# A two-layer graph network on one core: outer loops written out, first statistics moved, and a low part put between two residual sums

## The edit

Four things are changed. TensorE's loop over the first three row blocks is written out, with the loop over seven heads kept in each. The loops of TensorE, VectorE and ScalarE in the projection are written out; in ScalarE's order the high parts of the last pair of an eight-tile turn now come behind the transposed copy and the normalisation of later tiles, as they do everywhere else, where they came ahead of them. The variances of the first chunk go from group 1 of the last round to group 7 of the round before, the square root from group 2 to group 5 on ScalarE, and the coefficients from group 4 to group 5. Last, in the first tile of each chunk the subtraction `h1_rest` goes from behind both residual sums to between them, and in the very first chunk ahead of both.

```diff
@@ -893,7 +893,7 @@
                     if r == 0:
                         for n in LATE.get(g, ()):
                             fused_out(act, n)
-                    if r == R - 1 and g == 2:
+                    if r == R - 1 and g == 5:
                         root1(act, 0)
                     if r < (NB - 1) * H and g >= NG - 2:
                         build(r, g - (NG - 2))
@@ -1008,9 +1008,9 @@
                     degrees(dve)
                 if R - 5 <= r < R - 1 and g == NG - 2:
                     residual(dve, 0, 0, 0, r - (R - 5))
-                if r == R - 1 and g == 1:
+                if r == R - 2 and g == NG - 1:
                     variances(dve, 0)
-                if r == R - 1 and g == 4:
+                if r == R - 1 and g == 5:
                     coefficients1(dve, 0, 0)
             h1_rest(dve, 0, 0)
             h1_rest(dve, 1, 1)
@@ -1057,10 +1057,10 @@
             pe.wait_ge(fused_copied, 2 * NF)
             pe.wait_ge(w_low, 2 * FC)
             pe.wait_ge(val_ready, NT)
-            with pe.Fori(0, NB - 1) as b:
+            for b in range(NB - 1):
                 head(b * H, VP + 1, True)
                 with pe.Fori(1, H) as h:
-                    head(b * H + h, VP, True)
+                    head(h + b * H, VP, True)
             head((NB - 1) * H, VP + 1, False)
             with pe.Fori(1, H) as h:
                 head(h + (NB - 1) * H, VP, False)
@@ -1222,12 +1222,17 @@
 
                 for k in range(KC):
                     p = c * KC + k
+                    if first and k == 0:
+                        h1_rest(dve, p + 2, k)
                     if ahead and k < KC // 2:
                         residual(dve, c + 1, bp + e, 1 - e, 2 * k)
+                    if k == 0 and not first:
+                        h1_rest(dve, p + 2, k)
+                    if ahead and k < KC // 2:
                         residual(dve, c + 1, bp + e, 1 - e, 2 * k + 1)
                     if ahead and k == KC // 2 - 1:
                         variances(dve, c + 1)
-                    if ahead or k < KC - 2:
+                    if k > 0 and (ahead or k < KC - 2):
                         h1_rest(dve, p + 2, k)
                     if ahead and k == KC // 2 - 1:
                         coefficients1(dve, c + 1, 1 - e)
@@ -1242,7 +1247,7 @@
             dve.wait_ge(deg_ready, 6)
             tiles(0, 0, 0, True, True)
             tiles(1, 0, 1, False, True)
-            with dve.Fori(1, NPAIR - 1) as bp:
+            for bp in range(1, NPAIR - 1):
                 tiles(bp * 2, bp, 0, False, True)
                 tiles(bp * 2 + 1, bp, 1, False, True)
             tiles(NC - 2, NPAIR - 1, 0, False, True)
@@ -1278,34 +1283,28 @@
                     dst = gt[:, bass.ds(q, 1), k0:k1].rearrange("p o k s f -> p (o k) s f")
                     nc.scalar.activation(dst[:, :, 0, :], src, ACT.Copy).then_inc(th_ready, 1)
 
-            def tiles(bp, first, last):
-                p0, q0 = bp * PAIR, bp * KC
-                for i in range(PAIR):
-
-                    if i == KC // 2:
-                        root1(act, bp * 2 + 1)
-                    if i == KC + KC // 2 and not last:
-                        root1(act, bp * 2 + 2)
-                    if i > 0:
-                        products_out(p0 + i - 1, q0 + (i - 1) // 2, i - 1, first and i <= 4)
-                    if i < PAIR - 1 or not last:
-                        transposed(p0 + i + 1, i + 1)
-                    if i < PAIR - 2 or not last:
-                        normalise1(act, p0 + i + 2, bp * 2 + (i + 2) // KC, (i + 2) % PAIR)
-                    if first and i == 2:
-                        act.wait_ge(o_out, R * 16)
-                    if i % 2 == 0 and i > 0:
-                        highs(q0 + i // 2 - 1, i - 1, 0, 3)
-                if last:
-                    highs(q0 + KC - 1, PAIR - 1, 0, 1)
-                products_out(p0 + PAIR - 1, q0 + KC - 1, PAIR - 1, False)
-                highs(q0 + KC - 1, PAIR - 1, 1 if last else 0, 3)
+            def tile(p):
+
+                i = p % PAIR
+                if p % KC == KC // 2 and p // KC + 1 < NC:
+                    root1(act, p // KC + 1)
+                if p > 0:
+                    products_out(p - 1, (p - 1) // 2, i - 1, p <= 4)
+                if p < NT - 1:
+                    transposed(p + 1, i + 1)
+                if p < NT - 2:
+                    normalise1(act, p + 2, (p + 2) // KC, (p + 2) % PAIR)
+                if p == 2:
+                    act.wait_ge(o_out, R * 16)
+                if p % 2 == 0 and p > 0:
+                    highs(p // 2 - 1, i - 1, 0, 3)
 
             transposed(0, 0)
-            tiles(0, True, False)
-            with act.Fori(1, NPAIR - 1) as bp:
-                tiles(bp, False, False)
-            tiles(NPAIR - 1, False, True)
+            for p in range(NT):
+                tile(p)
+            highs(TH - 1, PAIR - 1, 0, 1)
+            products_out(NT - 1, TH - 1, PAIR - 1, False)
+            highs(TH - 1, PAIR - 1, 1, 3)
 
         def project_tensor(pe):
             def transposes(p, k):
@@ -1332,15 +1331,10 @@
             pe.wait_ge(stage_ready, 2 * NT)
             transposes(0, 0)
             pe.wait_ge(acc_ready, (R + 1) * NBK)
-            with pe.Fori(0, NC - 1) as c:
-                for k in range(KC):
-                    transposes(c * KC + k + 1, k + 1)
-                    products(c * KC + k, k)
-            for k in range(KC):
-                p = (NC - 1) * KC + k
-                if k < KC - 1:
-                    transposes(p + 1, k + 1)
-                products(p, k)
+            for p in range(NT):
+                if p < NT - 1:
+                    transposes(p + 1, p + 1)
+                products(p, p)
 
 
         xs_ld = [sem(f"xs_ld{i}") for i in range(4)]
```

## The program it belongs to

```python
# layer 0: graph attention
h = relu(layernorm(x)) @ W.T                      # (N, 8, 64)
e = leaky_relu(e_src[:, None] + e_dst[None, :], 0.2)
alpha = softmax(where(adj > 0, e, -inf), axis=1)
x = x + einsum('ijh,jhd->ihd', alpha, h)
# layer 1: self part and mean over the neighbours
h = relu(layernorm(x))
agg = (adj > 0) @ h / maximum(deg, 1)
out = concat([h @ W_self + b_self, agg @ W_nb + b_nb]) @ W_comb + b_comb
x = x + relu(out)
```

## The kernel as it stood

| what | us |
|---|---|
| median of three runs | 1771.33 |
| profiled execution | 1770.67 |
| its span | 1768.7 |
| TensorE busy | 1701.2 (96%) |
| VectorE busy | 1517.8 (86%) |
| ScalarE busy | 1189.1 (67%) |
| TensorE, matmuls of the rounds (L1030) | 941.7 |
| TensorE, matmuls of the projection (L1327) | 170.8 |
| TensorE's waits for `h1_rest` in the projection (L1315 for L1124), 9 times | 7.1 |

### One profiled run, no edit

The page is one execution under the profiler, slowest core; times in us unless marked ns, Lnnn a source line. Parts: engine busy times, 40 slices in busy tenths (PEclk is TensorE's granted clock), DMA queues, the critical chain, the costliest instruction groups (busy, mean ns, idle before and its releaser), DMA issues.

```text
span 1768.7 us, 49582 instructions
## 1 busy us (share of the span) xinstructions
PE 1701.2 (96%) x21282; PEld 1319.3 (75%) x21282; DVE 1517.8 (86%) x1866; ACT 1189.1 (67%) x1463; POOL 51.2 (3%) x83
## 2 busy tenths in 40 slices
PE   5799999999999999999999999999999999999998
PEld 5544499999999999999999999974444444444443
DVE  7899699999999999999999999976665876667764
ACT  4644599999999999899999999867776100001100
POOL 0023100000000000000000000000000000000000
PEclk7799999999999999999999999999999999999999
DMA  8299475555565555755544653316555444444420
GB/s 289 52 346 381 161 267 166 182 165 182 158 242 182 157 175 167 273 166 182 161 139 141 226 148 88 106 56 199 166 163 142 134 117 103 105 119 119 113 71 30
DMA packets 191134, 289.12 MB, mean 163 GB/s; under 512 B 80384, under 2 KB 113664, under 8 KB 181824
## 3 DMA queue, kind: packets, MB, share of 16 engines
q1 hardware_dynamic: 172960, 244.62, 44.0%
q0 software_dynamic: 9360, 34.87, 5.6%
q10 hardware_dynamic: 8720, 8.41, 1.4%
HBM read 219.50 MB, written 68.35 MB: 163 GB/s over the span
## 4 chain that ended last, share of the span: by engine, by line
PE 69%; DVE 22%; issue 5%; DMA 2%; ACT 2%; DVEq 0%; ACTq 0%; SPq 0%
PE PS L1030 39%; PE PS L1389 21%; PE PS L1327 6%; DVE arena L929 4%; DVE arena L935 4%; DVE arena L193 2%; DVE arena L913 2%; DMA vals_dram<-arena 2%; PE PS L261 2%; DVE arena L585 1%; DVE fused L1443 1%; DVE fused L443 1%; DVE region L1088 1%; PE PS L204 1%; DVE arena L1219 1%
## 5 line engine op out<-in xcount | busy, mean ns | idle before, releaser
L1030 PE MATMUL PS<-arena 128*128 128x130 f16 (+1 forms) x16384 | 941.7, 220 | 10.9 <-issue 9.5
L1030 PEld LDWEIGHTS PS<-arena 128*128 128x128 fp8e4 x16384 | 933.4, 98 | 12.5 <-issue 12.5
L855 ACT ACTIVATE arena<-arena,bias_j 128x1024 fp8e4<-128x1024 f32 x768 | 808.4, 1142 | 9.0 <-DVE arena L929 7.8
L929 DVE TENSOR_TENSOR arena<-arena,region 128x1024 int32<-128x1024 int32 x256 | 312.1, 1219 | 18.9 <-ACT arena L855 7.4
L935 DVE TENSOR_TENSOR arena<-arena,region 128x1024 int32<-128x1024 int32 x256 | 311.8, 1218 | 0.0
L1498 ACT ACTIVATE region<-PS 128x512 f32<-128x512 f32 x64 | 38.2, 597 | 350.0 <-PE PS L1389 348.7
L1389 PE MATMUL PS<-arena,fused 128*128 128x512 f16 x1024 | 223.6, 379 | 2.9 <-DVE fused L1443 2.9
L1389 PEld LDWEIGHTS PS<-arena,fused 128*128 128x128 fp8e4 x1024 | 100.1, 98 | 124.0 <-issue 3.4
L913 DVE TENSOR_SCALAR arena<-arena,negd_j 128x1024 uint8<-128x1024 f32 x256 | 191.4, 748 | 0.0
L1327 PE MATMUL PS<-fused,region 128*128 128x512 f16 x768 | 170.8, 379 | 0.3 <-ACT region L1256 0.3
L1389 PE MATMUL PS<-arena,region 128*128 128x512 f16 x768 | 168.5, 379 | 1.4 <-DVE region L1472 1.4
(11 more groups left out here) (156 smaller groups left out, 1160.2 us busy)
## 6 DMA issues: line engine op xcount, KB each, us to landing
arena<-vals_dram SPq DMA_DIRECT2D x256, 272.0 KB, 3.4
arena<-in_adj_dram SPq DMA_DIRECT2D x64, 1024.0 KB, 5.5
vals_dram<-arena POOLq DMA_DIRECT2D x32, 544.0 KB, 8.1
arena<-s_rows_dram SPq DMA_DIRECT2D x32, 512.0 KB, 4.6
maskT_dram<-region SPq DMA_DIRECT2D x8, 2048.0 KB, 11.2
region<-maskT_dram SPq DMA_DIRECT2D x16, 1024.0 KB, 9.6
region<-x_self_dram POOLq DMA_DIRECT2D x32, 512.0 KB, 5.0
attn_dram<-arena SPq DMA_DIRECT2D x32, 256.0 KB, 5.2
```

The lines of the kernel that those rows point to most:

```text
L855: last = nc.scalar.activation(stp[:, n % SRING, j, :].bitcast(FP8), srow[:, r % 2, :], ACT.Relu, bias=bias_j[:, h, t:t + 1], scale=BIG, sa ...
L929: nc.vector.tensor_tensor(words(mp[:, n % RING]), words(stp[:, n % SRING]), mask_words(b, g), ALU.bitwise_and).then_inc(mp_ready, 1)
L1030: last = nc.tensor.matmul(PS[:, k, o:o + n], branch[:, g % RING, j, q // 2 * P:(q // 2 + 1) * P].bitcast(FP8), vt[:, t, v:v + n], start=fi ...
```

## On the chip

The edit saved 0.74% of the run time.

The changed kernel took 1760.63 us (median of four, 1759.61 to 1761.96), beside 1772.49 us for the kernel before in the same comparison (1770.65 to 1773.96). The ratio is 0.9926, with a 95% interval of 0.9911 to 0.9941: 11.9 us less by the medians, 11.1 us less by the two spans. The forecast was 1763 us, within 1758 to 1768.5 us.

The account below looks back on a forecast made before the run. TensorE was taken to bound the kernel where the change acts, VectorE close behind in the first three blocks. 3.5 + 1.4 + 3.5 = 8.4 us off 1771.3 gave 1762.9 us, predicted as 1763, between 1758 and 1768.5 us.

Parts of the forecast that it names:

- Turning back in the loop over blocks: Attention rounds: straight code removes TensorE's pauses of 3.26 and 2.95 us at the block loop's turns; 3.5 of 6.2 us kept.
- Where TensorE would wait instead: Attention rounds: without the pauses VectorE's lead shrinks and TensorE at times waits for masked groups; only 3.5 us counted.
- Statistics in the last round: Last round: ScalarE waits 3.02 us for variances, copies late, TensorE stands 1.45 us; moved statistics remove this, 1.4 us.
- The projection: Projection: TensorE waits 7.1 us for the low part; the new order and subtraction's place save 3.5 us.
- this pause: Projection: the largest pauses, as 1.27 us once in eight tiles, come from high parts ahead of ScalarE's normalisation; new order removes them.
- the pauses of 0.48 us in later chunks: Projection, pauses of the other turns: 0.48 us, from the two residual sums ahead of the subtraction.
- some 0.6 us a chunk would stay: Projection, second tile of a chunk: both sums, lows and variances still precede the subtraction, so some 0.6 us stay.
- The way it could have ended slower: Entries into written-out code: six pauses of 3.1 us in place of two, 1778.8 us; chance of slower 0.03.
- these entries at nothing: Entries into written-out code: TensorE's third body runs on without such a pause, so straight code should cost nothing.

## Review

### Why the prediction was right, and where its steps missed

The main cause: the change took idle time of TensorE away in the attention rounds and in the projection, and TensorE, busy for 1700.1 of 1757.6 us, bounds the kernel. Between the traces of before and after 11.1 us went, 0.5 us ahead of the rounds, 5.8 us in the rounds, 4.7 us in the projection and 0.05 us behind it. That the kernel would be faster, by removed pauses and not by less work, was right, and 1760.63 us lies in the range of 1758 to 1768.5 us. The gain was forecast as 3.5 us for the loop over blocks, 1.4 us for the statistics and 3.5 us for the projection; this sum of 8.4 us was short of the 11.9 us between the medians, and the projection is the term that was most too small (4.71 us).

- **Turning back in the loop over blocks.** The prediction had the two pauses of 3.26 and 2.95 us go, with 3.5 of their 6.2 us kept, because VectorE would then set the pace. The pauses went, and with that loop alone put back they returned (3.32, 1.31 and 3.46 us) and the rounds took 961.3 us against 958.4 us on average of four kernels without it, which themselves spread over 2.1 us. The mechanism was right, and the size agrees within that spread. A further 0.5 us comes from the entry into the rounds, which wasn't counted: 2.01 us of pause before, 1.46 us after.
- **Where TensorE would wait instead.** The prediction named masked groups. That step was wrong in the place: TensorE waited nine times, 3.6 us in all, for ScalarE's copies out of its banks. The chain runs VectorE, ScalarE, TensorE: ScalarE's steps wait for VectorE to free their buffer (28.6 us after the change and 7.8 us before, between 300 and 1140 us), and the copies stand behind the steps. That VectorE would be the cause was right: it works 29.54 of 30.00 us there, and with the copies one group earlier TensorE waited for masked groups after all (0.20 us a round) and the pace stayed, 30.32 us a round against 30.31 us. TensorE by itself needs no more than 30.31 - 0.34 = 29.97 us.
- **Statistics in the last round.** 1.4 us were counted, since ScalarE's wait for the variances made its copies late. With the statistics put back ScalarE waited 3.01 us and TensorE's pause of 1.44 us returned: the mechanism was right. The rounds took 1.0 us more, which is less than their spread of 2.1 us between kernels with equal code, so the worth of the 1.4 us is not shown.
- **The projection.** 3.5 us were counted, for ScalarE's new order and for the subtraction's place, and 4.71 us came. With only the projection's code put back the stretch took 199.07 us again, against 194.36 us. ScalarE's order, the high parts no longer ahead of a copy and a normalisation that TensorE is waiting for, carries 2.67 us of it (198.43 us without the new order and the new place, 195.76 us with the order alone); the forecast was right about this pause. The subtraction's new place gives 1.40 us (195.76 against 194.36 us), mostly in the first chunk, where it stands ahead of both residual sums; that chunk's pause, 1.07 us before the change, was missed. The forecast also had the new place take away the pauses of 0.48 us in later chunks. That step was wrong: a chunk takes 23.37 us with it and 23.38 us without. The pause goes in the first tile and grows by as much in the second, where both sums, the lows and the variances still stand ahead of the subtraction, as the forecast had said of that tile. That some 0.6 us a chunk would stay was right (0.70 us). Writing the loops out gives the last 0.64 us (199.07 against 198.43 us), also not counted; what in the loops costs it was not shown.
- **The way it could have ended slower**, that every entry into newly written-out code pauses TensorE by some 3.1 us, did not come: where block 1 begins, at 460.92 us, TensorE goes on without a pause. The forecast put these entries at nothing, and that was not quite so: three new pauses without a releaser, of 0.22, 0.73 and 0.16 us, stand in the first pass through the loop over seven heads in blocks 0, 1 and 3. What causes them was not shown.

What is left: the rounds gained 5.8 us between two traces, while the loop (2.9 us) and the statistics (1.0 us) explain 3.9 us. Kernels with equal code in the rounds differ by 2.1 us there, so the remaining 1.9 us can't be told from that spread, and their cause stays open.

### What to carry to other kernels

Look for an engine's idle time that the profile gives to "issue" and see whether it falls where a large loop turns back; straight code took that pause away here. Before counting all of it, look how busy the next engine is: VectorE, busy for 236.66 of 241.20 us, let only some 3 of 8 us of pauses turn into gain, and moving the copies that TensorE then waited for gained nothing. An output that no one is waiting for yet (here the high parts) belongs behind the copy and the normalisation that the bounding engine needs next; this order alone was worth 2.67 us.

### What the runs showed of the hardware

The small loop turned back without any pause, the large one paused each time. The loop over seven heads turns six times in a block, and in the kernel before TensorE was busy for 240.50 of the 241.20 us from 462.10 to 703.30 us, with all six turns of block 1 (of blocks 0 to 3) in it. The 0.70 us of idle time are not theirs: 0.49 us belong to the next long pause, which began at 702.81 us, and 0.22 us stand in the block's first group. At the outer loop's turns TensorE stood 3.26 and 2.95 us, and 0.22 and 1.03 us more 25 matmuls later. In the kernel before a round has 544 matmuls and as many weight loads (4352 matmuls in the eight rounds of that block, 1088 instructions of the two kinds a round), so the inner loop's body is about 1088 such instructions and the outer loop's about 2176.

The first pause began at 458.77 us. The kernel before moved one packet on the instruction queue between 458 and 459 us (the view of the transfers there):

```profile
q8 instruction: 1, 0.02, 7.5%
```

and another between 462 and 463 us, when TensorE had begun again. With the loop put back alone they came at 703 to 704 and 707 to 708 us, around its second pause. Between 475 and 690 us, with seven heads run through, seven such packets of 16 KB moved for all engines together, all of them before 520 us. From there to 702 us there was none, and all six turns of the inner loop lie there (the first just ahead of 527.40 us, where TensorE's matmuls L204 stand behind the next head's group 0).

The packet alone is not the pause. After the change one moved between 460 and 461 us too, where block 1 begins in straight code, and TensorE went on. The queue's packets are not told apart by engine, so that TensorE waited for its own instructions at the outer turns is the reading that fits, and not one that the view states.

The Trainium skill, in "Runtime: NRT & Kernel Launch", section "Instruction fetch mechanics", says that TensorE's instruction memory holds 2048 instructions, refilled in blocks of 256, and that a taken branch whose target isn't in the current window of two pages waits for a fetch. The traces agree with a wait at a taken branch and with the figure of 2048: the body of about 1088 is below it and showed no pause, that of about 2176 is above it and paused for 2.95 and 3.26 us. They don't agree with a window of two pages, if a page is such a block: the body of about 1088 is more than the 512 instructions of two blocks, and its branch back was taken six times without a pause or a packet. No run here varied the size of a body, so where the limit lies between the two was not shown.
